# A two-layer graph network: the second layer's projection in fp32 instead of three fp16 products

## The chip, the core and the metric

One Trainium2 chip, of which the kernel uses one core. The metric is the device time of one execution in microseconds (us), the median of three runs. TensorE is PE in the rows (PEld its weight loads), VectorE is DVE, ScalarE is ACT, GpSimd is POOL, SyncE is SP.

## What is computed

4096 nodes with 512 features, a dense 4096 x 4096 adjacency matrix of 0 and 1, and two layers, each on the ReLU of a layer norm of its input, each added to its input:

```python
h = jnp.maximum(_layernorm(x, axis=-1), 0.0)
x = x + _L0_gnn_ref(h, adj, W, a_src, a_dst)        # attention over neighbours, 8 heads of 64
h = jnp.maximum(_layernorm(x, axis=-1), 0.0)
# layer 1
mask = (adj > 0).astype(x.dtype)
deg = jnp.sum(mask, axis=1, keepdims=True)
agg = mask @ h / jnp.maximum(deg, 1.0)
combined = jnp.concatenate([h @ W_self + b_self, agg @ W_nb + b_nb], axis=-1)
x = x + jax.nn.relu(combined @ W_comb + b_comb)
```

The kernel folds layer 1's weights ahead of time: `W_self @ W_comb[:512]` and `W_nb @ W_comb[512:]`, two fused matrices of 512 x 512. A row of h is multiplied by both. The first product, with the fused bias, is kept as the node's own part; the second is what the mask sums up over neighbours.

## The kernel before

It works in five stages, each a block of its own with a barrier behind it. 128 rows of nodes make a tile; there are 32.

- **Mask and first projection** (lines 158 to 376): the adjacency matrix is read, turned into bytes, transposed on TensorE and stored; beside it each tile is normalised, transposed and multiplied by W in fp32: `h0T` and `WT` are fp32, 4 products of 128x512 a tile at line 374 and 4 of 16 columns at line 376, after 4 fp32 transposes at line 368.
- **Values** (lines 419 to 566): for each of 8 heads the values are scaled on VectorE (`value`, line 508), cut into a high and a low fp16 half (ScalarE line 560; VectorE, `rest`, line 516) and stored (SP, line 435). In between, TensorE fuses the weights: transposes of Wp (line 463), the bias (line 468), 16 fp32 products of 128x512 (line 473), twice. ScalarE copies the results out at fixed places in its loop over the heads (`copied`, line 545: the transposed Wp at heads 1 and 5, the fused matrix at 3 and 7). The fused matrix is stored in `w_parts`, as an fp16 high part (scaled by 64) and an fp16 low part that VectorE makes by subtraction (`weights_rest`, line 523, once behind head 4 and once at the end). The second round of TensorE's transposes waits for the first of these (`w_lo_ready`). Last, VectorE adds the bias row (line 539).
- **Attention** (lines 626 to 814): 32 rounds of masked attention; TensorE is fed by ScalarE and VectorE, and SP loads a row of scores (`srow`), blocks of mask and values. It holds the greater part of the time and isn't touched.
- **Second layer's projection** (lines 853 to 1055): blocks of 8 tiles. VectorE adds the attention's output to x (line 893), takes statistics (line 897) and makes a block's coefficients (`coefficients`, lines 904 to 922), in two halves for the first block. ScalarE normalises a tile (`normalise`, line 983) twice, once as fp32 `h1` and once as the fp16 high part `h1_parts[..., 0]`; VectorE subtracts to get the fp16 low part (`h1_rest`, line 940). TensorE transposes both parts, 8 transposes of 128x128 (line 1030), ScalarE copies the 1024 columns back (`transposed`, line 990), and TensorE does the products (line 1042): for each of two matrices and 4 chunks of 128 features, high by high, high by low, low by high. The own part `sf` goes out through VectorE (line 929) and SP (line 868), the neighbours' part is cut into `gh` (ScalarE, line 995) and `gl` (VectorE, line 932), both kept in SBUF.
- **Aggregation** (lines 1068 to 1125): 2048 matmuls of the mask by `gh` and `gl`, 128x512 each.

The order within a stage is written out by hand for each engine, and semaphores tie the engines together. In the projection TensorE does the transposes of tile t+1 and then the products of tile t; the products of a tile wait for its copied transposes and for the evictions of tile t-2. VectorE's order per tile is two steps of the next block's residual (in the first four tiles of a block), the subtraction for tile t+2, then the evictions of tile t:

```python
if ahead or k < KB - 2:
    h1_rest(b * KB + k + 2, k)
products_out(b, k)
```

Of the kernel before, what the change touches and what calls it, by code (L numbers as in the profile page):

```python
# [4 lines left out]
F32 = mybir.dt.float32  # L5
# [21 lines left out]
HSCALE = 2.0 ** 8  # L27
WSCALE = 2.0 ** 6
# [13 lines left out]
def build(nc, x, adj, W, a_src, a_dst, W_self, b_self, W_nb, b_nb, W_comb, b_comb, out):  # L42
# [27 lines left out]
    with whole:  # L70
# [13 lines left out]
        identh = sb(whole, "identh", [P, P], FP16)  # L84
# [19 lines left out]
        w_parts = fused[:, 0:2 * FC, :].bitcast(FP16).rearrange("p k (s f) -> p k s f", s=2)  # L104
# [9 lines left out]
        with ExitStack() as ctx:  # L114
# [43 lines left out]
            with nc.Block() as block:  # L158
# [17 lines left out]
                def _(pool):  # L176
# [3 lines left out]
                    nc.gpsimd.memset(identh[:], 0.0).then_inc(ident_set, 1)  # L180
                    pool.wait_ge(ident_set, 3)
                    for m in (identf, identb, identh):
                        nc.gpsimd.affine_select(out=m[:], in_=m[:], compare_op=ALU.not_equal, fill=1.0, base=0,
                                                pattern=[[-1, P]], channel_multiplier=1).then_inc(ident_set, 1)
# [147 lines left out]
                def _(pe):  # L332
                    pe.wait_ge(ident_set, 6)
# [51 lines left out]
        with ExitStack() as ctx:  # L385
# [20 lines left out]
            b_in, wide, fused_ps, fused_copied, w_lo_ready = (sem(n) for n in ("b_in", "wide", "fused_ps", "fused_copied", "w_lo_ready"))  # L406
# [12 lines left out]
            with nc.Block() as block:  # L419
# [32 lines left out]
                def _(pe):  # L452
# [3 lines left out]
                    for i in range(2):  # L456
                        pe.wait_ge(wp_in[i], 16)
                        if i:
                            pe.wait_ge(fused_copied, 2)
                            pe.wait_ge(w_lo_ready, 1)  # L460
# [17 lines left out]
                def _(dve):  # L478
# [40 lines left out]
                    def weights_rest(i):  # L519

                        dve.wait_ge(fused_copied, 2 * i + 2)
                        ks = slice(i * FC, (i + 1) * FC)
                        nc.vector.scalar_tensor_tensor(out=w_parts[:, ks, 1, :], in0=PS[:, B_W:B_W + FC, :], scalar=WSCALE,
                                                       in1=w_parts[:, ks, 0, :], op0=ALU.mult, op1=ALU.subtract).then_inc(w_lo_ready, 1)

                    value(0, 0)
                    value(0, 1)
                    for h in range(H):
# [6 lines left out]
                        if h == 4:  # L535
                            weights_rest(0)
                    weights_rest(1)
# [4 lines left out]
                def _(act):  # L542
                    def copied(dst, b0, banks, done, scale=1.0):
                        act.wait_ge(fused_ps, done)
                        nc.scalar.activation(dst, PS[:, b0:b0 + banks, :], ACT.Copy, scale=scale).then_inc(fused_copied, 1)
# [8 lines left out]
                    for h in range(H):  # L554
# [8 lines left out]
                        if h == 3:  # L563
                            act.wait_ge(dg_out, 32)
                            copied(w_parts[:, 0:FC, 0, :], B_W, FC, 2, WSCALE)
                        if h == 5:
                            copied(WpT[:], B_W, FC, 3)
                        if h == 7:
                            copied(w_parts[:, FC:2 * FC, 0, :], B_W, FC, 4, WSCALE)
# [261 lines left out]
        with ExitStack() as ctx:  # L831
            UNSCALE = 1.0 / (HSCALE * WSCALE)
            h1 = sb(ctx, "h1", [P, 2, F], F32)
            h1_parts = sb(ctx, "h1_parts", [P, 2, 2, F], FP16)
            h1T = sb(ctx, "h1T", [P, 2, 2 * FC, P], FP16)
# [8 lines left out]
            x1_ready, st1, sd1_ready, ln_ready, h1_ready, h1_lo_ready, hT_ps, hT_ready, both_ps, self_ready, gh_ready, gl_ready = (  # L844
                sem(n) for n in ("x1_ready", "st1", "sd1_ready", "ln_ready", "h1_ready", "h1_lo_ready", "hT_ps", "hT_ready",
# [7 lines left out]
            with nc.Block() as block:  # L853
# [33 lines left out]
                def _(dve):  # L887
# [11 lines left out]
                    def coefficients(b, e, k0=0, k1=KB):  # L899
# [20 lines left out]
                        ln(5, nc.vector.tensor_scalar(tmp1[:, ks], tmp1[:, ks], -0.5 * HSCALE, 1.5 * HSCALE, ALU.mult, ALU.add))  # L920
# [4 lines left out]
                    def products_out(b, k):  # L925
# [3 lines left out]
                        nc.vector.scalar_tensor_tensor(out=sf[:, k % 2], in0=PS[:, 2 + k % 2, :], scalar=UNSCALE, in1=bias_row,  # L929
                                                       op0=ALU.mult, op1=ALU.add).then_inc(self_ready, 1)  # L930
                        dve.wait_ge(gh_ready, t + 1)
                        nc.vector.scalar_tensor_tensor(out=gl[:, bass.ds(t, 1)].rearrange("p o f -> p (o f)"), in0=PS[:, 4 + k % 2, :],
                                                       scalar=GSCALE * UNSCALE, in1=gh[:, bass.ds(t, 1)].rearrange("p o f -> p (o f)"),
                                                       op0=ALU.mult, op1=ALU.subtract).then_inc(gl_ready, 1)

                    def h1_rest(t, k):

                        dve.wait_ge(h1_ready, t + 1)
# [212 lines left out]
```

## Time and profile before

| | us |
|---|---|
| median of 3 runs | 2036.05 (2033.49 to 2040.35) |
| the profiled execution's own time | 2043.31 |
| its span, first to last instruction | 2041.3 |
| TensorE busy | 1873.0 (92%) |
| VectorE busy | 1358.7 (67%) |
| ScalarE busy | 1173.5 (57%) |
| stage of the values | about 315 to 410 |
| first to last product of the second layer's projection | 1401.06 to 1589.3 |
| aggregation, 2048 matmuls | from 1593.10 |

The share of busy time is a mean over stages with different limits, so the timeline and the windows are read stage by stage. A row of the timeline has its start in us from the span's start, its length, engine, line and instruction; consecutive instructions of a kind are merged (x24), and a bracket tells how long the engine was idle before and what released it. A matmul's own record (0.38 us for 512 columns of fp16) is longer than the step from one to the next, since they overlap. In the windows a row gives the stretch, its length, then each engine's busy time with the count of instructions.

### The profile page before, as it was taken

How to read it: one execution, taken by the hardware profiler on the slowest of the kernel's cores; microseconds unless marked ns; L12 is line 12 of the kernel's file. 1: busy time of each engine (PE TensorE's matmuls, PEld its weight loads, DVE VectorE, ACT ScalarE, POOL GpSimd, SP SyncE). 2: the span in 40 equal slices, each digit the busy share in tenths (PEclk: the TensorE clock that was granted, in tenths of full speed). 3: DMA queues.
4: the chain of work that ended last, by engine and by line, in shares of the span. 5: the costliest groups of instructions: out<-in, count | busy, mean ns of one | idle time of the engine just before them, and what ended most of it. 6: DMA issues, size and time to landing. Idle time of an engine off the chain costs nothing. (4 is left out here: it accounts for less than half of the span.)

```text
span 2041.3 us, 49362 instructions
## 1 busy us (share of the span) xinstructions
PE 1873.0 (92%) x21320; PEld 1438.1 (70%) x21320; DVE 1358.7 (67%) x1596; ACT 1173.5 (57%) x1378; POOL 24.8 (1%) x50
## 2 busy tenths in 40 slices
PE   2688885579999999999999999995999999999999
PEld 2466662279999999999999999993444444444444
DVE  5777877979999999999999999976663111011011
ACT  0466664488898899889889888963554000000000
POOL 0000001000000000000000000000000000000000
PEclk9999996789999999999999999997999999999999
DMA  9799974693233533344333333328532332333310
GB/s 308 258 345 337 351 269 156 259 312 104 83 105 104 178 92 104 104 125 145 104 88 99 104 99 88 104 87 265 175 129 88 125 105 89 104 104 92 100 63 21
DMA packets 190605, 304.75 MB, mean 149 GB/s; under 512 B 14368, under 2 KB 100640, under 8 KB 189536
## 3 DMA queue, kind: packets, MB, share of 16 engines
q1 hardware_dynamic: 141968, 252.60, 38.2%
q10 hardware_dynamic: 43552, 33.56, 5.0%
q0 software_dynamic: 5040, 18.09, 2.6%
q8 instruction: 15, 0.25, 0.0%
q14 instruction: 30, 0.25, 0.0%
HBM read 235.68 MB, written 68.55 MB: 149 GB/s over the span
## 5 line engine op out<-in xcount | busy, mean ns | idle before, releaser
L802 PE MATMUL PS<-vt,mp 128*128 128x130 f16 x8192 | 958.2, 219 | 17.4 <-DVE mm L739 17.4
L804 PE MATMUL PS<-vt,mm 128*128 128x130 f16 x8192 | 958.2, 220 | 0.0
L681 ACT ACTIVATE stp<-srow,bias_j 128x1024 fp8e4<-128x1024 f32 x768 | 805.7, 1144 | 91.0 <-DVE o_sb L771 82.4
L802 PEld LDWEIGHTS PS<-vt,mp 128*128 128x128 fp8e4 x8192 | 802.8, 98 | 18.2 <-issue 18.2
L804 PEld LDWEIGHTS PS<-vt,mm 128*128 128x128 fp8e4 x8192 | 791.7, 97 | 0.0
L733 DVE TENSOR_TENSOR mp<-stp,region 128x1024 int32<-128x1024 int32 x256 | 313.0, 1222 | 64.5 <-PE PS L804 32.6
L739 DVE TENSOR_TENSOR mm<-mp,region 128x1024 int32<-128x1024 int32 x256 | 311.8, 1218 | 0.0
L1110 DVE SCALAR_TENSOR_TENSOR fin<-PS,rdeg,xs 128x512 f32<-128x512 f32 x32 | 24.0, 751 | 400.7 <-PE PS L1096 400.7
L1096 PE MATMUL PS<-gh,m1a 128*128 128x512 f16 x512 | 195.1, 381 | 3.8 <-DVEq L1103 3.8
L717 DVE TENSOR_SCALAR stp<-srow,negd_j 128x1024 uint8<-128x1024 f32 x256 | 191.3, 747 | 6.2 <-DMA srow<-s_rows_dram 6.2
L1096 PE MATMUL PS<-gl,m1a 128*128 128x512 f16 x512 | 195.1, 381 | 0.0
L1096 PE MATMUL PS<-gh,region 128*128 128x512 f16 x512 | 194.0, 379 | 0.0
L1096 PE MATMUL PS<-gl,region 128*128 128x512 f16 x512 | 194.0, 379 | 0.0
L1042 PE MATMUL PS<-fused,h1T 128*128 128x512 f16 x768 | 173.7, 384 | 0.0
L374 PE MATMUL PS<-WT,h0T 128*128 128x512 f32 x256 | 120.9, 616 | 24.2 <-ACT h0T L319 24.2
L1042 PEld LDWEIGHTS PS<-fused,h1T 128*128 128x128 f16 x768 | 74.5, 99 | 85.7 <-issue 4.0
L324 ACT ACTIVATE stage<-PS 128x1024 uint8<-128x1024 bf16 x128 | 120.6, 1035 | 9.2 <-DMA maskT_dram<-stage 9.2
L374 PEld LDWEIGHTS PS<-WT,h0T 128*128 128x128 f32 x256 | 47.2, 194 | 79.0 <-issue 71.6
L1096 PEld LDWEIGHTS PS<-gh,m1a 128*128 128x128 fp8e4 x512 | 50.3, 98 | 65.2 <-issue 5.4
L1096 PEld LDWEIGHTS PS<-gl,m1a 128*128 128x128 fp8e4 x512 | 50.3, 98 | 60.9 <-issue 1.1
L1096 PEld LDWEIGHTS PS<-gh,region 128*128 128x128 fp8e4 x512 | 50.1, 98 | 60.4
L1096 PEld LDWEIGHTS PS<-gl,region 128*128 128x128 fp8e4 x512 | 50.1, 98 | 60.4
(125 smaller groups left out, 1253.8 us busy)
## 6 DMA issues: line engine op xcount, KB each, us to landing
vt<-vals_dram SPq DMA_DIRECT2D x256, 260.0 KB, 2.7
adj_in<-in_adj_dram SPq DMA_DIRECT2D x32, 2048.0 KB, 10.1
vals_dram<-parts SPq DMA_DIRECT2D x8, 2080.0 KB, 6.7
region<-in_x_dram SPq DMA_DIRECT2D x8, 2048.0 KB, 10.7
maskT_dram<-stage ACTq DMA_DIRECT2D x32, 512.0 KB, 8.2
srow<-s_rows_dram SPq DMA_DIRECT2D x32, 512.0 KB, 4.5
region<-maskT_dram SPq DMA_DIRECT2D x16, 1024.0 KB, 9.1
xs<-x_self_dram POOLq DMA_DIRECT2D x32, 512.0 KB, 4.2
```

Of the source, the lines that this page charges most:

```text
L324: nc.scalar.activation(stage[:, q % 2, 2 * c:2 * c + 2, :], bank16(c, BF16).rearrange("p (t i) -> p t i", t=2), ACT.Copy, scale=ONE8).then ...
L374: nc.tensor.matmul(PS[:, B_H, :], h0T[:, q % 2, k, :], WT[:, k, :], start=k == 0, stop=k == FC - 1)
L681: last = nc.scalar.activation(stp[:, n % SRING, j, :].bitcast(FP8), srow[:, r % 2, :], ACT.Relu, bias=bias_j[:, h, t:t + 1], scale=BIG, sa ...
L717: nc.vector.tensor_scalar(stp[:, n % SRING, GA, :], srow[:, r % 2, :], negd_j[:, h, t:t + 1], ONE8, ALU.is_gt, ALU.mult).then_inc(dve_step ...
L733: nc.vector.tensor_tensor(words(mp[:, n % RING]), words(stp[:, n % SRING]), words(mt[:, b % 2, g * GJ:(g + 1) * GJ, :]), ALU.bitwise_and). ...
L739: nc.vector.tensor_tensor(words(mm[:, n % RING]), words(mp[:, n % RING]), words(mt[:, b % 2, g * GJ:(g + 1) * GJ, :]), ALU.bitwise_xor).th ...
L802: nc.tensor.matmul(PS[:, k, 0:VP], mp[:, g % RING, j, ks].bitcast(FP8), vt[:, t, 0:VP], start=first, stop=not first, skip_group_check=True)
L804: last = nc.tensor.matmul(PS[:, k, VP:VALW], mm[:, g % RING, j, ks].bitcast(FP8), vt[:, t, VP:VALW], start=False, stop=True, skip_group_ch ...
L1042: last = nc.tensor.matmul(PS[:, bank + k % 2, :], h1T[:, k % 2, hp * FC + c, :], w_parts[:, i * FC + c, wp, :], start=c == 0 and hp == wp, ...
L1096: ins = nc.tensor.matmul(PS[:, ti, :], m1_[:, j, ti * P:(ti + 1) * P].bitcast(FP8), g_[:, j, :], start=j == 0 and g_ is gh, stop=j == NT - ...
L1110: nc.vector.scalar_tensor_tensor(out=fin[:, ti % 2], in0=PS[:, ti, :], scalar=rdeg[:, bass.ds(t, 1)], in1=xs[:, ti, 1, :], op0=ALU.mult, o ...
```

## The change

The fused weights are kept whole in fp32 in `fused`, the normalised tile only as the fp32 `h1`. Both halves, their scales and the unscaling go, and so do ScalarE's second activation, VectorE's two subtractions (`h1_rest`, `weights_rest`), the semaphores `h1_lo_ready` and `w_lo_ready`, and the fp16 identity. TensorE transposes 4 fp32 chunks of a tile and does 8 products of fp32 by fp32.

```diff
...
@@ -84 +81,0 @@
-        identh = sb(whole, "identh", [P, P], FP16)
@@ -104 +100,0 @@
-        w_parts = fused[:, 0:2 * FC, :].bitcast(FP16).rearrange("p k (s f) -> p k s f", s=2)
@@ -180,3 +176,2 @@
-                    nc.gpsimd.memset(identh[:], 0.0).then_inc(ident_set, 1)
-                    pool.wait_ge(ident_set, 3)
-                    for m in (identf, identb, identh):
+                    pool.wait_ge(ident_set, 2)
+                    for m in (identf, identb):
@@ -333 +328 @@
-                    pe.wait_ge(ident_set, 6)
+                    pe.wait_ge(ident_set, 4)
...
@@ -460 +454,0 @@
-                            pe.wait_ge(w_lo_ready, 1)
@@ -519,7 +512,0 @@
-                    def weights_rest(i):
-                        dve.wait_ge(fused_copied, 2 * i + 2)
-                        ks = slice(i * FC, (i + 1) * FC)
-                        nc.vector.scalar_tensor_tensor(out=w_parts[:, ks, 1, :], in0=PS[:, B_W:B_W + FC, :], scalar=WSCALE,
-                                                       in1=w_parts[:, ks, 0, :], op0=ALU.mult, op1=ALU.subtract).then_inc(w_lo_ready, 1)
@@ -535,3 +521,0 @@
-                        if h == 4:
-                            weights_rest(0)
-                    weights_rest(1)
@@ -543 +527 @@
-                    def copied(dst, b0, banks, done, scale=1.0):
+                    def copied(dst, b0, banks, done):
@@ -545 +529 @@
-                        nc.scalar.activation(dst, PS[:, b0:b0 + banks, :], ACT.Copy, scale=scale).then_inc(fused_copied, 1)
+                        nc.scalar.activation(dst, PS[:, b0:b0 + banks, :], ACT.Copy).then_inc(fused_copied, 1)
@@ -565 +549 @@
-                            copied(w_parts[:, 0:FC, 0, :], B_W, FC, 2, WSCALE)
+                            copied(fused[:, 0:FC, :], B_W, FC, 2)
@@ -569 +553 @@
-                            copied(w_parts[:, FC:2 * FC, 0, :], B_W, FC, 4, WSCALE)
+                            copied(fused[:, FC:2 * FC, :], B_W, FC, 4)
@@ -832 +815,0 @@
-            UNSCALE = 1.0 / (HSCALE * WSCALE)
@@ -834,2 +817 @@
-            h1_parts = sb(ctx, "h1_parts", [P, 2, 2, F], FP16)
-            h1T = sb(ctx, "h1T", [P, 2, 2 * FC, P], FP16)
+            h1T = sb(ctx, "h1T", [P, 2, FC, P], F32)
...
@@ -920 +902 @@
-                        ln(5, nc.vector.tensor_scalar(tmp1[:, ks], tmp1[:, ks], -0.5 * HSCALE, 1.5 * HSCALE, ALU.mult, ALU.add))
+                        ln(5, nc.vector.tensor_scalar(tmp1[:, ks], tmp1[:, ks], -0.5, 1.5, ALU.mult, ALU.add))
@@ -929,2 +911 @@
-                        nc.vector.scalar_tensor_tensor(out=sf[:, k % 2], in0=PS[:, 2 + k % 2, :], scalar=UNSCALE, in1=bias_row,
-                                                       op0=ALU.mult, op1=ALU.add).then_inc(self_ready, 1)
+                        nc.vector.tensor_tensor(sf[:, k % 2], PS[:, 2 + k % 2, :], bias_row, ALU.add).then_inc(self_ready, 1)
@@ -933 +914 @@
-                                                       scalar=GSCALE * UNSCALE, in1=gh[:, bass.ds(t, 1)].rearrange("p o f -> p (o f)"),
+                                                       scalar=GSCALE, in1=gh[:, bass.ds(t, 1)].rearrange("p o f -> p (o f)"),
@@ -936,7 +916,0 @@
-                    def h1_rest(t, k):
-                        dve.wait_ge(h1_ready, t + 1)
-                        dve.wait_ge(hT_ps, t + 1)
-                        nc.vector.tensor_tensor(h1_parts[:, k % 2, 1], h1[:, k % 2], h1_parts[:, k % 2, 0],
-                                                ALU.subtract).then_inc(h1_lo_ready, 1)
@@ -951,2 +924,0 @@
-                            if ahead or k < KB - 2:
-                                h1_rest(b * KB + k + 2, k)
@@ -961,3 +932,0 @@
-                        if k0 == 0:
-                            h1_rest(0, 0)
-                            h1_rest(1, 1)
@@ -982,4 +951,2 @@
-                        for h1_ in (h1[:, k % 2], h1_parts[:, k % 2, 0]):
-                            last = nc.scalar.activation(h1_, x1[:, e, k], ACT.Relu, bias=nmr1[:, e, k:k + 1],
-                                                        scale=rstd1[:, e, k:k + 1])
-                        last.then_inc(h1_ready, 1)
+                        nc.scalar.activation(h1[:, k % 2], x1[:, e, k], ACT.Relu, bias=nmr1[:, e, k:k + 1],
+                                             scale=rstd1[:, e, k:k + 1]).then_inc(h1_ready, 1)
@@ -990 +957 @@
-                        nc.scalar.activation(h1T[:, p % 2], bank16(p % 2, FP16).rearrange("p (k c) -> p k c", k=2 * FC), ACT.Copy).then_inc(hT_ready, 1)
+                        nc.scalar.activation(h1T[:, p % 2], PS[:, p % 2, :].rearrange("p (k c) -> p k c", k=FC), ACT.Copy).then_inc(hT_ready, 1)
@@ -996 +963 @@
-                                             scale=GSCALE * UNSCALE).then_inc(gh_ready, 1)
+                                             scale=GSCALE).then_inc(gh_ready, 1)
@@ -1027 +994 @@
-                        pe.wait_ge(h1_lo_ready, t + 1)
+                        pe.wait_ge(h1_ready, t + 1)
@@ -1029,3 +996,2 @@
-                        for c in range(2 * FC):
-                            last = nc.tensor.transpose(bank16(k % 2, FP16)[:, c * P:(c + 1) * P],
-                                                       h1_parts[:, k % 2, c // FC, c % FC * P:(c % FC + 1) * P], identh[:])
+                        for c in range(FC):
+                            last = nc.tensor.transpose(PS[:, k % 2, c * P:(c + 1) * P], h1[:, k % 2, c * P:(c + 1) * P], identf[:])
@@ -1040,5 +1006,2 @@
-                                for hp, wp in ((0, 0), (0, 1), (1, 0)):
-                                    last = nc.tensor.matmul(PS[:, bank + k % 2, :], h1T[:, k % 2, hp * FC + c, :],
-                                                            w_parts[:, i * FC + c, wp, :],
-                                                            start=c == 0 and hp == wp, stop=c == FC - 1 and hp == 1)
+                                last = nc.tensor.matmul(PS[:, bank + k % 2, :], h1T[:, k % 2, c, :], fused[:, i * FC + c, :],
+                                                        start=c == 0, stop=c == FC - 1)
```

In TensorE's queue at the opening of the projection, before (two tiles' products, with `h_parts` the fp16 halves):

```order
L1030 MATMUL PS<-identh,h_parts 128x128 x8
L1035 REGISTER_ALU
L1036 REGISTER_ALU
L1042 MATMUL PS<-fused,h1T 128x512 x24
L1030 MATMUL PS<-identh,h_parts 128x128 x8
L1035 REGISTER_ALU
L1042 MATMUL PS<-fused,h1T 128x512 x24
```

and now (`h` is the fp32 tile):

```order
L997 MATMUL PS<-identf,h 128x128 x4
L1001 REGISTER_ALU
L1002 REGISTER_ALU
L1006 MATMUL PS<-fused,h1T 128x512 x8
L997 MATMUL PS<-identf,h 128x128 x4
L1001 REGISTER_ALU
L1006 MATMUL PS<-fused,h1T 128x512 x8
```

Each tile has 4 transposes instead of 8, and 8 products instead of 24, in the same places.

VectorE's queue there, before; the first rows end the coefficients of the first half block, the last are tile 0's share of the loop:

```order
L922 SCALAR_TENSOR_TENSOR nmr<-mv,rstd 128x4
L940 TENSOR_TENSOR h_parts<-h,h_parts 128x512 x2
L893 TENSOR_TENSOR region<-region 128x512
...
L893 TENSOR_TENSOR region<-region 128x512
L897 BN_STATS stats<-region 128x6
L893 TENSOR_TENSOR region<-region 128x512
L897 BN_STATS stats<-region 128x6
L940 TENSOR_TENSOR h_parts<-h,h_parts 128x512
L929 SCALAR_TENSOR_TENSOR sf<-PS,fused 128x512
L932 SCALAR_TENSOR_TENSOR gl<-PS,gh 128x512
```

and now:

```order
L904 SCALAR_TENSOR_TENSOR nmr<-mv,rstd 128x4
L875 TENSOR_TENSOR region<-region 128x512
L879 BN_STATS stats<-region 128x6
...
L875 TENSOR_TENSOR region<-region 128x512
L879 BN_STATS stats<-region 128x6
L875 TENSOR_TENSOR region<-region 128x512
L879 BN_STATS stats<-region 128x6
L911 TENSOR_TENSOR sf<-PS,fused 128x512
L913 SCALAR_TENSOR_TENSOR gl<-PS,gh 128x512
```

The subtractions that stood ahead of the second half block's residual, and ahead of each tile's evictions, are gone.

VectorE's queue at the end of the stage of the values, before:

```order
L516 SCALAR_TENSOR_TENSOR parts<-parts,val 128x32x65
L508 TENSOR_TENSOR val<-region,bm 128x32x64
L510 COPY val<-bm 128x32
L516 SCALAR_TENSOR_TENSOR parts<-parts,val 128x32x65 x3
L523 SCALAR_TENSOR_TENSOR fused<-PS,fused 128x4x512
L539 TENSOR_TENSOR fused<-fused,bc_row 128x512
```

and now:

```order
L510 SCALAR_TENSOR_TENSOR parts<-parts,val 128x32x65
L502 TENSOR_TENSOR val<-region,bm 128x32x64
L504 COPY val<-bm 128x32
L510 SCALAR_TENSOR_TENSOR parts<-parts,val 128x32x65 x3
L523 TENSOR_TENSOR fused<-fused,bc_row 128x512
```

Only the addition of the bias row is left behind the last three halves.

## Rows read from the trace of the kernel before

**Rows 1.** Windows: busy of PE, PEld, DVE, ACT, POOL; clock; DMA share; GB/s.

```profile
160.00:310.00 150.00, 133.28 (x1009) 89.84 (x1006) 114.95 (x137) 99.92 (x119) 0.00 (x0) 0.99 0.91 312
...
1432.00:1578.00 146.00, 145.97 (x831) 72.59 (x832) 77.51 (x158) 75.48 (x106) 0.00 (x0) 1.00 0.38 133
...
1593.10:2037.00 443.90, 443.87 (x2048) 200.71 (x2048) 44.72 (x62) 0.00 (x0) 17.17 (x32) 1.00 0.29 90
```

**Rows 2.** TensorE's timeline, second layer: start, length, line, tiles, [idle before].

```profile
1398.72 1.03 PE L1030 MATMUL PS<-identh,h_parts 128*128 128x128 f16 x8 [17.90 <-DVE h_parts L940]
...
1401.06 6.09 PE L1042 MATMUL PS<-fused,h1T 128*128 128x512 f16 x24
...
1411.02 1.03 PE L1030 MATMUL PS<-identh,h_parts 128*128 128x128 f16 x8 [3.88 <-DVE h_parts L940]
...
1411.85 7.52 PE L1042 MATMUL PS<-fused,h1T 128*128 128x512 f16 x24
...
1419.65 5.34 PE L1042 MATMUL PS<-fused,h1T 128*128 128x512 f16 x24
...
1432.04 0.62 PE L1030 MATMUL PS<-identh,h_parts 128*128 128x128 f16 x8 [1.41 <-DVE h_parts L940]
...
1573.16 5.34 PE L1042 MATMUL PS<-fused,h1T 128*128 128x512 f16 x24
...
1578.34 0.61 PE L1030 MATMUL PS<-identh,h_parts 128*128 128x128 f16 x8
...
1578.79 10.52 PE L1042 MATMUL PS<-fused,h1T 128*128 128x512 f16 x48
...
1593.10 0.38 PE L1096 MATMUL PS<-gh,m1a 128*128 128x512 f16 x1 [3.79 <-DVEq L1103]
```

**Rows 3.** fp32 matmuls: page, costliest groups; last row TensorE's timeline.

```profile
L374 PE MATMUL PS<-WT,h0T 128*128 128x512 f32 x256 | 120.9, 616 | 24.2 <-ACT h0T L319 24.2
...
L374 PEld LDWEIGHTS PS<-WT,h0T 128*128 128x128 f32 x256 | 47.2, 194 | 79.0 <-issue 71.6
...
L368 PE MATMUL PS<-identf,h 128*128 128x128 f32 x128 | 19.6, 276 | 3.1 <-ACT h L316 3.1
...
391.21 13.90 PE L473 MATMUL PS<-Wc,WpT 128*128 128x512 f32 x32
```

**Rows 4.** Timelines of ScalarE and VectorE in the projection's opening.

```profile
1396.37 0.81 ACT L983 ACTIVATE h<-region,nmr,rstd 128x512 f32<-128x512 f32 x1 [1.39 <-DVE nmr L922]
...
1399.80 1.02 ACT L990 ACTIVATE h1T<-PS 128x1024 f16<-128x1024 f16 x1 [0.50 <-PE PS L1030]
...
1399.93 0.68 DVE L893 TENSOR_TENSOR region<-region 128x512 f32<-128x512 f32 x1
...
1407.28 0.16 DVE L922 SCALAR_TENSOR_TENSOR nmr<-mv,rstd 128x4 f32<-128x4 f32 x1
...
1427.45 0.69 DVE L929 SCALAR_TENSOR_TENSOR sf<-PS,fused 128x512 f32<-128x512 f32 x1 [3.49 <-DMA x_self_dram<-sf]
```

**Rows 5.** Timelines of VectorE, then ScalarE, end of the stage of values.

```profile
380.85 2.28 DVE L523 SCALAR_TENSOR_TENSOR fused<-PS,fused 128x2048 f16<-128x2048 f32 x1
...
398.90 6.79 DVE L516 SCALAR_TENSOR_TENSOR parts<-parts,val 128x2080 f16<-128x2080 f16 x3
...
409.26 0.68 DVE L539 TENSOR_TENSOR fused<-fused,bc_row 128x512 f32<-128x512 f32 x1
...
378.29 3.83 ACT L560 ACTIVATE parts<-val 128x2080 f16<-128x2080 f32 x2 [4.14 <-DMA vals_dram<-parts]
...
386.96 1.88 ACT L545 ACTIVATE WpT<-PS 128x2048 f32<-128x2048 f32 x1 [4.83 <-PE PS L463]
...
416.10 2.19 ACT L681 ACTIVATE stp<-srow,bias_j 128x1024 fp8e4<-128x1024 f32 x2 [8.59 <-DMA srow<-s_rows_dram]
```

**Rows 6.** Windows, DMA in last two columns, end of the stage of values.

```profile
398.00:400.00 2.00, 2.00 (x6) 0.95 (x5) 2.00 (x3) 1.43 (x1) 0.00 (x0) 1.00 0.00 0
...
410.00:412.00 2.00, 0.00 (x0) 0.00 (x0) 0.00 (x0) 0.00 (x0) 0.00 (x0) 0.50 1.16 399
```

More of the change, by code:

```diff
@@ L26 @@
 ONE8 = 56.0
-HSCALE = 2.0 ** 8
-WSCALE = 2.0 ** 6
 SLOPE = 0.2
@@ L405, in build @@
             val_ready, hi_ready, lo_ready = (sem(n) for n in ("val_ready", "hi_ready", "lo_ready"))
-            b_in, wide, fused_ps, fused_copied, w_lo_ready = (sem(n) for n in ("b_in", "wide", "fused_ps", "fused_copied", "w_lo_ready"))
+            b_in, wide, fused_ps, fused_copied = (sem(n) for n in ("b_in", "wide", "fused_ps", "fused_copied"))
             wp_in = [sem(f"wp_in{i}") for i in range(2)]
@@ L842, in build @@
             nmr1 = sb(ctx, "nmr1", [P, 2, KB], F32)
-            x1_ready, st1, sd1_ready, ln_ready, h1_ready, h1_lo_ready, hT_ps, hT_ready, both_ps, self_ready, gh_ready, gl_ready = (
-                sem(n) for n in ("x1_ready", "st1", "sd1_ready", "ln_ready", "h1_ready", "h1_lo_ready", "hT_ps", "hT_ready",
+            x1_ready, st1, sd1_ready, ln_ready, h1_ready, hT_ps, hT_ready, both_ps, self_ready, gh_ready, gl_ready = (
+                sem(n) for n in ("x1_ready", "st1", "sd1_ready", "ln_ready", "h1_ready", "hT_ps", "hT_ready",
                                  "both_ps", "self_ready", "gh_ready", "gl_ready"))
```

## The prediction

> **What bounds the kernel now.** I read the profile from the end backwards. The first view, busy time by stretch, says which engine fills each stage [rows 1]. In the stage that is changed (the second layer's normalisation and projection, 1388 to 1593 us) TensorE is busy 145.97 of 146.00 us, VectorE 77.51 and ScalarE 75.48, and the granted clock is 1.00, so of its two levels 2.4 GHz. The aggregation behind it is TensorE again, 443.87 of 443.90 us. So in this stage time is TensorE's own work, and the relief on VectorE and ScalarE is worth nothing while TensorE still has more to do than either.
>
> The second view is TensorE's order of time [rows 2]. A tile of 128 rows is 8 transposes and 24 products. From 1573.16 to 1578.79 is one full step, 5.63 us; the transposes take 1578.79 - 1578.34 = 0.45, the products the other 5.18, or 0.216 each. 28 such steps lie between 1419.65 and 1578.79 (159.14 us = 28 x 5.63 + 1.5, the 1.5 being one wait at 1432.04). The opening is less tidy: tile 0's products at 1401.06, a gap of 3.88 us ahead of 1411.02, tile 1's products from 1411.85 taking 7.52 where a steady tile's record has 5.34, at the lower clock that followed the gap. The last products end at 1578.79 + 2 x 5.18 = 1589.15.
>
> The third view gives the price of whole fp32 operands, which the kernel has elsewhere [rows 3]. The first layer's projection has 4 products of 128x512 a tile, 128 in all, and the trace has 256 records of them: **two records per fp32 product**. In the fusion of the weights 32 such records in a row last 13.90 us. A record's own 0.59 us (the mean of 0.616 holds slow ones) is mostly overlap, so the step is (13.90 - 0.59) / 31 = 0.429 us, a product 0.859. Against the half-precision step of 0.216 that is the time of four products, where the kernel now does three.
>
> **The change part by part.** *The products.* 32 tiles x 24 half-precision products go, 32 x 8 fp32 products come: per tile 16 x 0.429 = 6.87 us instead of 5.18. The 8 fp16 transposes become 4 of fp32. Those exist in the first layer too: 128 records, 19.6 us busy in 32 groups of 4, 0.61 a group with 0.276 for the last, so (0.61 - 0.276) / 3 = 0.11 a step [rows 3] and 0.44 a tile, as before. The new step is 6.87 + 0.44 = **7.31 us**, 1.68 more than 5.63.
>
> The weight loads behind these products also differ: an fp32 one takes 0.194 us [rows 3]. All these records, each with its load, stand back to back in this trace at 0.429, so a load fits under the record ahead of it, and I charge nothing. At a change from transposes to products a load of 0.19 has only a record of 0.11 above it; nothing to 0.1 us a tile, up to 3 us in all, is kept for the range. The Trainium skill ("TensorE: Matmul & The Clock Gate", section on the weight-path perf modes) says that the fast weight load is on only where the type is not FP32. The rows bear that out (0.194 here); by that rule, with the loads not covered at all, the case would be the third rival below.
>
> *VectorE and ScalarE in this stage.* The subtraction that made the low half (one of 0.69 us a tile), the second normalising activation (0.81) and half of the 1024-element copy go. They lay under TensorE's 5.63 and are worth nothing in the steady part. Work left on them per tile is well under half of 7.31 [rows 1].
>
> *The opening of this stage.* Here the removed work is on the path, so I follow the queue. ScalarE's first activation of tile 0 starts at 1396.37; at present the second one, tile 1's two and the subtractions put off the transposes to 1398.72 and the copy to 1399.80 [rows 4]. Now the transposes can go at 1397.2, right behind the first activation. About 1.1 us (as 1398.72 to 1399.80) later comes the copy, half of the present 1.02 us and a little, 0.6; with 0.2 us until TensorE starts (1399.80 + 1.02 to 1401.06) tile 0's products start at 1399.1. They last 6.87 plus what the lower clock costs: between 0.75 (tile 0 now, 6.09 against 5.34) and 2.18 (tile 1 now, 7.52 against 5.34); I take 1.7, nearer the second, as an fp32 product holds more of the same passes. End 1407.7.
>
> VectorE's second half of the first block began at 1399.93, since two subtractions that waited for ScalarE stood ahead of it, and gave its coefficients at 1407.44 [rows 4]. Without them it begins at 1396.3, 3.6 us sooner, and ends at 1403.8; ScalarE's copy and activation of tile 2 follow to 1405.3. That is ahead of 1407.7, so the gap of 3.88 is gone, and with it the second slow tile. Tile 1's products start at 1407.7 + 0.44 = 1408.1 instead of 1411.85.
>
> The wait of 1.5 at 1432.04 came from a subtraction behind an eviction of VectorE that sat 3.49 us for a store to land, until 1427.45 [rows 4]. That store stands in SP's queue behind a block of rows out and a block of attention in, which SP starts once the first mask has landed, at a moment that the change doesn't move; so I let it land as late as now. But tile 4's products, the first to need that eviction (ready at 1428.7), are due at 1408.1 + 3 x 7.31 = 1430.0, and the transposes no longer wait for VectorE. So it costs nothing by 1.3 us; if it lands later, up to 1.5 us comes back.
>
> Then 29 steps to tile 30 and two sets of products: 1408.1 + 29 x 7.31 + 2 x 6.87 = **1633.8** against 1589.15. The stage is 44.7 us longer. The rest of it (last evictions, the barrier, 3.8 us until the aggregation starts at 1593.10) is unchanged, as is the aggregation.
>
> *The stage of the values (315 to 410 us).* VectorE is packed there and loses two instructions of 2.28 us [rows 5]. The first, at 380.85, moves everything behind it 2.28 forward. It had also held back TensorE's second fusion: its transposes, now done just ahead of 386.96, no longer wait for that subtraction and fit under the 4.14 us in which ScalarE waits for a store, so ScalarE's copy goes right behind its halves at 378.29 + 3.83 = 382.1, and TensorE's 32 records end by 384.0 + 16.4 = 400.4 (13.90 plus 2.5 for the lower clock; an estimate between 0.75 and twice 2.18) instead of 405.1. The second, just ahead of 409.26, goes outright. VectorE's last three halves, now 398.90 to 405.69, end at 403.4, the bias row at 404.1 instead of 409.94: **up to 5.8 us**.
>
> What is late next is DMA. The first row of scores, asked for right behind the barrier, was there at 416.10 [rows 5]. The 16 engines moved nothing from 398 to 400 and still 399 GB/s from 410 to 412 [rows 6]: the last two stores of values, 2.08 MB each, whose moment of issue shifts by 2.28, not by 5.8. The scores stand behind them in the same queue. So I take **2.3 us**, the row of the instruction ahead of the store, and keep nothing and 5.8 as ends.
>
> *Nothing:* the fp16 identity on GpSimd at the very start (one short select, ahead of a stage whose DMA share is 0.91 [rows 1]), the two scales, and the two evictions of the weights, as long in either type.
>
> **Sum:** +44.7 - 2.3 = +42.4 us. The profiled execution took 2043.3 us (span 2041.3), 7.3 above the median of the three timed runs, 2036.05. So the profiled one of the changed kernel should show a span of 2083.7, and the median should be 2036.05 + 42.4 = **2078.5 us**, 2.1% slower. A measurement of this kernel can tell some 0.3%, 6 us, from no change.
>
> **The rivals.** *The hand-over gives all.* If the scores are not held by the stores, the values stage gives back 5.8 us and not 2.3: 2078.5 - 3.5 = 2075.0. For it: the transfers ahead are only partly in the same engines' way. Against: those 399 GB/s [rows 6].
>
> *The other side: one record a product.* If an fp32 product with these operands took one record of 0.429, TensorE would need 8 x 0.429 + 0.44 = 3.87 us a tile, below 5.63 and still above VectorE's and ScalarE's share, and 256 x 0.429 = 110 us would go from the forecast: 1968.6, faster by 67. It decides where a product costs under 0.65 us (5.18 / 8). Against it: two records for each of 128 products of the same form [rows 3]; nothing in the code asks for another form. The Trainium skill ("Perfetto Trace Analysis", section on engine utilization) halves TensorE's output rate for FP32_LOW_HIGH; read as the price of a whole product, that gives this case. The trace shows the halved rate, but twice per product.
>
> *Loads uncovered.* If each of the 512 loads of 0.19 us stood beside its record, 97 us more: 2176. Against: 0.429 from record to record with the load inside.
>
> *No change.* TensorE's 1.68 us a tile would have to be made up elsewhere; no row offers 42 us, and the built program does have 8 fp32 products per tile. Only if the stage were not TensorE's would it be 2034; [rows 1] exclude that almost.
>
> **How the numbers follow.** Forecast 0.81, hand-over 0.12, one record 0.03, loads 0.03, no change 0.01. Slower by over 0.3%: 0.96; within: 0.01; faster: 0.03. The range holds the first two: down to 2075.0 and 3.5 less for the spread of the runs (2033.5 to 2040.4), 2071; up to 2078.5 + 2.3 (no hand-over gain) + 3 (changes of load) + 1.5 (the store), 2086.
>
> **What would show it.** Right: 512 records of the changed line, 0.429 us from one to the next; steps of 7.3 us; no wait of TensorE between tile 0 and tile 2; the last products ending some 225 us after tile 1's begin; the attention stage starting 2 to 3 us sooner, with its first scores landing near 414 and the bias row done near 404. Wrong: 256 records, or steps over 7.5 us, a lower granted clock in the steady part, or waits of TensorE on VectorE there.

## The result, and the profile after

The changed kernel takes **2079.28 us** (median of 4 runs, 2078.45 to 2079.94) against 2036.51 us of the kernel before (median of 4). The ratio is 1.020, with a 95% interval of 1.0181 to 1.0218: 2.0% slower, inside the forecast range (2078.5, from 2071 to 2086). The profiled execution took 2079.92 us, its span is 2078.1.

First the windows of the projection's steady part (stretch, its length, busy time of PE, PEld, VectorE, ScalarE, GpSimd with counts, granted clock, DMA share, GB/s), to be read beside [rows 1]:

```profile
1420.00:1610.00 190.00, 190.00 (x521) 89.19 (x520) 64.05 (x138) 46.99 (x81) 0.00 (x0) 1.00 0.30 104
```

TensorE has no idle time, VectorE is busy for a third of the stretch, and the granted clock is 1.00, the higher level. The profile's groups of the changed line, the matmul and its weight loads:

```profile
L1006 PE MATMUL PS<-fused,h1T 128*128 128x512 f32 x512 | 226.1, 595 | 0.0
...
L1006 PEld LDWEIGHTS PS<-fused,h1T 128*128 128x128 f32 x512 | 95.3, 191 | 108.7 <-issue 108.7
```

There are 512 records for 256 products, and the loads stay at 0.19 us as in [rows 3]. TensorE's timeline through the stage answers to [rows 2]:

```profile
1389.88 1.97 PE L997 MATMUL PS<-identf,h 128*128 128x128 f32 x8 [16.41 <-ACT h L951]
1391.86 8.31 PE L1006 MATMUL PS<-fused,h1T 128*128 128x512 f32 x16
1400.02 0.60 PE L997 MATMUL PS<-identf,h 128*128 128x128 f32 x4
1400.45 7.03 PE L1006 MATMUL PS<-fused,h1T 128*128 128x512 f32 x16
1407.32 0.60 PE L997 MATMUL PS<-identf,h 128*128 128x128 f32 x4
1407.76 7.03 PE L1006 MATMUL PS<-fused,h1T 128*128 128x512 f32 x16
...
1605.02 7.03 PE L1006 MATMUL PS<-fused,h1T 128*128 128x512 f32 x16
1611.88 0.60 PE L997 MATMUL PS<-identf,h 128*128 128x128 f32 x4
1612.32 13.90 PE L1006 MATMUL PS<-fused,h1T 128*128 128x512 f32 x32
1629.99 0.59 PE L1059 MATMUL PS<-gh,m1a 128*128 128x512 f16 x1 [3.77 <-DVEq L1066]
```

From 1400.45 to 1612.32 there are 29 steps and nothing else: 211.87 / 29 = 7.306 us. A record's 0.592 us taken off, 16 of them stand at (7.03 - 0.59) / 15 = 0.429. Tile 0's products take 8.31 instead of 7.03, and no gap precedes tile 1's. The first of them ran at the lower clock, behind 16.41 us in which TensorE had been idle; two windows of the same columns:

```profile
1391.00:1393.00 2.00, 1.98 (x6) 1.10 (x6) 1.97 (x4) 0.60 (x1) 0.00 (x0) 0.50 1.05 387
...
1395.00:1397.00 2.00, 2.00 (x6) 0.82 (x5) 1.37 (x7) 0.55 (x2) 0.00 (x0) 1.00 1.19 292
```

The end of the stage of the values, in VectorE's, ScalarE's and TensorE's timelines, answers to [rows 5]. This execution was 5.09 us earlier than the profiled one of before when the stage began (309.82 against 314.91 us, VectorE's first instruction):

```profile
377.14 1.85 ACT L529 ACTIVATE WpT<-PS 128x2048 f32<-128x2048 f32 x1
...
379.05 16.43 PE L467 MATMUL PS<-Wc,WpT 128*128 128x512 f32 x32 [4.33 <-ACT WpT L529]
...
391.81 6.79 DVE L510 SCALAR_TENSOR_TENSOR parts<-parts,val 128x2080 f16<-128x2080 f16 x3
...
398.51 0.69 DVE L523 TENSOR_TENSOR fused<-fused,bc_row 128x512 f32<-128x512 f32 x1
...
408.92 16.73 ACT L665 ACTIVATE stp<-srow,bias_j 128x1024 fp8e4<-128x1024 f32 x16 [11.05 <-DMA srow<-s_rows_dram]
...
408.92 0.75 DVE L701 TENSOR_SCALAR stp<-srow,negd_j 128x1024 uint8<-128x1024 f32 x1 [9.72 <-DMA srow<-s_rows_dram]
...
415.35 0.27 PE L786 MATMUL PS<-vt,mp 128*128 128x130 f16 x1 [19.88 <-DVE mm L723]
```

Counted from the stage's beginning, the bias row is done at 398.51 + 0.69 - 309.82 = 89.4 us instead of 409.94 - 314.91 = 95.0, so 5.6 sooner, but the first scores are there at 99.1 instead of 101.2, only 2.1 sooner. The other 3.6 became waiting: VectorE, idle for 9.72 us ahead of its first use of the scores, had been idle for 6.15 there before:

```profile
416.10 0.75 DVE L717 TENSOR_SCALAR stp<-srow,negd_j 128x1024 uint8<-128x1024 f32 x1 [6.15 <-DMA srow<-s_rows_dram]
```

So the time goes by stages, in the two profiled executions (each stage from VectorE's first instruction in it, or TensorE's first matmul where named):

| | before | after | difference |
|---|---|---|---|
| until the stage of the values | 314.91 | 309.82 | -5.09 |
| from there to the attention's first matmul | 107.61 | 105.53 | -2.08 |
| from there to the projection's first instruction | 966.21 | 966.03 | -0.18 |
| projection, to the aggregation's first matmul | 204.37 | 248.61 | **+44.24** |
| aggregation to the end of the span | 448.2 | 448.1 | -0.1 |

The first line is not the change's. In the nine profiles of this study the first stage ends anywhere from 304.5 to 314.9 us, with kernels of either kind at both ends (before 314.9, and 304.5 and 306.8 for two kernels with its code in that stage; after 309.8, with 305.5, 305.8 and 309.7 to 310.0 for its relatives). It is why the span grew by only 36.8: without it the other lines give 44.24 - 2.08 - 0.18 - 0.1 = 41.9. The medians lie 42.8 apart.

### The profile page after: what moved, and what is told of

The parts are those of the page before. It is cut to its first block and busy times, and to the rows that moved or that the text cites. A ratio compares the mean times of both kernels' runs of the same rounds, so it can differ in the third digit from the quotient of the medians.

```text
span 2078.1 us, 48493 instructions
## 1 busy us (share of the span) xinstructions
PE 1926.7 (93%) x20936; PEld 1458.7 (70%) x20936; DVE 1333.6 (64%) x1562; ACT 1137.5 (55%) x1346; POOL 24.3 (1%) x48
## 5 line engine op out<-in xcount | busy, mean ns | idle before, releaser
L1006 PE MATMUL PS<-fused,h1T 128*128 128x512 f32 x512 | 226.1, 595 | 0.0
L1006 PEld LDWEIGHTS PS<-fused,h1T 128*128 128x128 f32 x512 | 95.3, 191 | 108.7 <-issue 108.7
L911 DVE TENSOR_TENSOR sf<-PS,fused 128x512 f32<-128x512 f32 x32 | 22.1, 691 | 150.0 <-PE PS L1006 141.4
L962 ACT ACTIVATE gh<-PS 128x512 f16<-128x512 f32 x32 | 19.1, 597 | 171.5 <-PE PS L1006 171.5
## 6 DMA issues: line engine op xcount, KB each, us to landing
adj_in<-in_adj_dram SPq DMA_DIRECT2D x32, 2048.0 KB, 10.4
```

The lines of the kernel that those rows point to most:

```text
L911: nc.vector.tensor_tensor(sf[:, k % 2], PS[:, 2 + k % 2, :], bias_row, ALU.add).then_inc(self_ready, 1)
L1006: last = nc.tensor.matmul(PS[:, bank + k % 2, :], h1T[:, k % 2, c, :], fused[:, i * FC + c, :], start=c == 0, stop=c == FC - 1)
```

## The experiments

**The values' hand-over.** VectorE's two instructions and TensorE's wait for the first were put back into the changed kernel, as an addition of zero times PSUM, which changes no value:

```diff
+                            pe.wait_ge(w_lo_ready, 1)
...
+                        nc.vector.scalar_tensor_tensor(out=fused[:, ks, :], in0=PS[:, B_W:B_W + FC, :], scalar=0.0,
+                                                       in1=fused[:, ks, :], op0=ALU.mult, op1=ALU.add).then_inc(w_lo_ready, 1)
...
+                        if h == 4:
+                            weights_rest(0)
+                    weights_rest(1)
```

> The changed kernel, with the two 2.28 us instructions of VectorE and TensorE's wait for the first of them put back into the stage of the values (they add zero times PSUM to the fused weights, so nothing is left out). The projection stays in fp32. The theory (hand-over held by the two last stores of values, 2.3 us): the attention's first matmul is 2.3 us later than in the changed kernel, counted from the first store of values, and the time is 2 to 3 us above 2079.3. The rival (the whole gain of 5.8 is handed over): 5 to 6 us later and 2085. A third (the stage's end does not matter): no shift.

The time was 2082.3 us (2078.6 to 2086.3), too wide to size 2 us. The profile does: the stage of the values began at 305.48, and TensorE's timeline has

```profile
413.53 0.27 PE L797 MATMUL PS<-vt,mp 128*128 128x130 f16 x1 [17.35 <-DVE mm L734]
```

which is 108.05 us into it, 2.5 later than the changed kernel's 105.53, while the bias row ends 6.2 later (95.54 against 89.38). Over all profiles with VectorE's two instructions the attention starts 107.4 to 108.2 us into the stage, over all without them at 105.5 to 106.4. So about 2 us are handed over, and the rival with 5.8 is out.

**What holds the hand-over.** The first load of scores was started from ScalarE's queue, past the stores of values in SP's:

```diff
-                    load_srow(0)
...
+                    act.dma_start(srow[:, 0, :], s_rows[0, 0].unsqueeze(0).to_broadcast([P, IB])).then_inc(srow_ld[0], 16)
```

> The changed kernel, with the attention stage's first load of scores started from ScalarE's DMA queue instead of SP's, where it stands behind the last stores of values. It tests what holds the hand-over. The theory in its first form (the order of the one queue holds it): the scores land 2 to 4 us sooner, and the attention's first matmul comes up to 3.5 us sooner, 102 to 103.5 us behind the start of the stage of the values instead of 105.5. The rival (the 16 engines are full, whichever queue asks): no more than 1 us sooner. A third: the block of mask or the values land later and take over the wait.

The time was 2079.1 us. Its timeline, the issue and ScalarE's first use:

```profile
395.09 0.40 ACTq L679 DMA_DIRECT2D srow<-s_rows_dram  x1
...
405.26 19.86 ACT L664 ACTIVATE stp<-srow,bias_j 128x1024 fp8e4<-128x1024 f32 x19 [11.55 <-DMA srow<-s_rows_dram]
```

10.2 us lie between them, against 9.4 in the changed kernel (issue at 399.48, use at 408.92), and the attention begins 105.9 us into the stage, no sooner than in the changed kernel. So it is not the order of SP's queue. The windows of the same run show the engines occupied across it, at some 400 GB/s for the first 4 us, in which the last store was under way, and then, by the order of issue, with the scores, the first mask and the first values:

```profile
396.00:398.00 2.00, 0.00 (x0) 0.00 (x0) 0.00 (x0) 0.00 (x0) 0.00 (x0) 0.50 1.02 399
398.00:400.00 2.00, 0.00 (x0) 0.00 (x0) 0.00 (x0) 0.00 (x0) 0.00 (x0) 0.50 1.14 401
400.00:402.00 2.00, 0.00 (x0) 0.00 (x0) 0.00 (x0) 0.00 (x0) 0.00 (x0) 0.50 0.90 182
402.00:404.00 2.00, 0.00 (x0) 0.00 (x0) 0.00 (x0) 0.00 (x0) 0.00 (x0) 0.50 0.78 260
```

The traces hold one thing more. These are the issues of the last store of values and of the first scores on SP's queue, in the kernel before and in the changed one, and the last store in this run:

```profile
405.72 0.32 SPq L435 DMA_DIRECT2D vals_dram<-parts  x1
410.23 0.32 SPq L633 DMA_DIRECT2D srow<-s_rows_dram  x1
...
398.63 0.32 SPq L430 DMA_DIRECT2D vals_dram<-parts  x1
399.48 0.32 SPq L617 DMA_DIRECT2D srow<-s_rows_dram  x1
...
394.24 0.32 SPq L430 DMA_DIRECT2D vals_dram<-parts  x1
```

The scores were asked for 4.5 us behind the last store before, and 0.85 us behind it in the other two. ScalarE's first use came 10.4, 10.3 and 11.0 us behind that store, and 10.2 to 11.1 in all nine profiles. So asking sooner brought the scores no sooner: they came a nearly fixed time behind the last store, and its issue moved from 90.8 to 88.8 us into the stage, which is the 2 us handed over. This fits full engines, but no run changed the stores themselves, so that they hold the scores is not shown by an experiment.

**The relief on VectorE and ScalarE.** The changed kernel, with the halves of a tile made again and waited for, but not used by the products (ScalarE's copy keeps its shorter form):

```diff
-                        nc.scalar.activation(h1[:, k % 2], x1[:, e, k], ACT.Relu, bias=nmr1[:, e, k:k + 1],
...
+                        for h1_ in (h1[:, k % 2], h1_parts[:, k % 2, 0]):
+                            last = nc.scalar.activation(h1_, x1[:, e, k], ACT.Relu, bias=nmr1[:, e, k:k + 1],
...
+                                h1_rest(b * KB + k + 2, k)
...
-                        pe.wait_ge(h1_ready, t + 1)
+                        pe.wait_ge(h1_lo_ready, t + 1)
```

> The changed kernel, with ScalarE's second activation and VectorE's subtraction back in the projection stage; TensorE's transposes wait for the subtraction again, but take the fp32 tile, so the fp16 halves are made and not used. The theory (the relief is worth something only in the opening): steps of 7.31 us as in the changed kernel; tile 0's products start some 2 us later, and tile 1's 3 to 4 us later, counted from the first coefficients, so the time is 3 to 5 us above 2079.3. The rival (the relief of VectorE and ScalarE is what holds the steady step at 7.31): steps of 7.6 us and more, and 2090 or above.

The time was 2081.2 us (2079.1 to 2083.6), 1.9 above the changed kernel where 3 to 5 were expected, but its own runs spread by 4.5. TensorE's timeline:

```profile
1395.10 8.41 PE L1021 MATMUL PS<-fused,h1T 128*128 128x512 f32 x16
1405.15 0.67 PE L1012 MATMUL PS<-identf,h 128*128 128x128 f32 x4 [1.63 <-DVE h_parts L922]
1405.65 7.03 PE L1021 MATMUL PS<-fused,h1T 128*128 128x512 f32 x16
1412.52 0.60 PE L1012 MATMUL PS<-identf,h 128*128 128x128 f32 x4
```

Counted from the projection's first instruction, tile 0's products start at 12.25 (changed kernel 10.48), tile 1's at 22.80 (19.07), and the last end at 248.57 (244.84). The whole difference, 3.73, is made in the opening, with the wait of 1.63 for VectorE in it; the steps stay at 7.31. The rival, by which the relief holds the steady step, is out.

**Four half-precision products.** The kernel before, with low by low as well:

```diff
-                                for hp, wp in ((0, 0), (0, 1), (1, 0)):
+                                for hp, wp in ((0, 0), (0, 1), (1, 0), (1, 1)):
...
```

> The kernel before with a fourth half-precision product, low by low, in each chunk: 32 instead of 24 a tile. Nothing is left out. The theory (a whole fp32 product costs TensorE the time of four half-precision ones, and the two further records explain the whole of the steady step): 32 x 0.2157 + 0.45 = 7.35 us a step, 0.04 above the changed kernel's 7.31; with the opening as in the kernel before, the time is that of the run with the halves put back, 2081 to 2084. The rival (a whole fp32 product is dearer or cheaper than its passes): a step away from 7.3 by more than 0.1.

TensorE's timeline:

```profile
1505.90 7.07 PE L1042 MATMUL PS<-fused,h1T 128*128 128x512 f16 x32
1512.81 0.61 PE L1030 MATMUL PS<-identh,h_parts 128*128 128x128 f16 x8
1513.26 7.07 PE L1042 MATMUL PS<-fused,h1T 128*128 128x512 f16 x32
```

A step is 1513.26 - 1505.90 = 7.36 us, and the last products end 249.97 us into the stage, against 248.57 for fp32 with the same opening: 31 steps of 0.045. So in TensorE's time a whole fp32 product is four half-precision ones, within 1%. The time was 2086.5 us (ratio 1.0253, 1.0233 to 1.0272), 2.5 above the expectation's upper end. The expectation had taken the run with the halves back as its measure, but that run has not VectorE's two instructions in the stage of the values, and this one has: its attention begins 107.4 us into that stage, against 105.8 there. Counted from the kernel before it fits: the last products come 249.97 - 200.58 = 49.4 us later, and with the 2037.0 of the kernel before, run beside it, that gives 2086.4.

**The opening by itself.** The kernel before, with the subtraction on GpSimd:

```diff
+                @block.gpsimd
+                def _(pool):
+                    with pool.Fori(0, NT // 2) as tp:
+                        for k in range(2):
+                            t = tp * 2 + k
+                            pool.wait_ge(h1_ready, t + 1)
+                            pool.wait_ge(hT_ps, t + 1)
+                            nc.gpsimd.tensor_tensor(h1_parts[:, k, 1], h1[:, k], h1_parts[:, k, 0],
+                                                    ALU.subtract).then_inc(h1_lo_ready, 1)
...
-                            if ahead or k < KB - 2:
-                                h1_rest(b * KB + k + 2, k)
...
-                        if k0 == 0:
-                            h1_rest(0, 0)
-                            h1_rest(1, 1)
```

> The kernel before (three fp16 products), with the subtraction that makes a tile's low half on GpSimd instead of VectorE. It tests the opening by itself: nothing is left out, and TensorE's work is as before. The theory (VectorE's queue in the opening cost TensorE a gap of 3.9 us, 2.2 us at the lower clock, and later the wait of 1.5 us on a store): steps stay at 5.63 us, the gap ahead of tile 1's products shrinks or goes, the wait near tile 4 goes, and the time falls 4 to 8 us below the kernel before, to 2029 to 2032. The rival (the opening's gap comes from something else, such as the coefficients' own chain or a transfer): no change, 2036. If GpSimd's subtraction is slower than 4 us a tile it shows as waits of TensorE in every step.

The time was 2029.5 us (ratio 0.9969, 0.9956 to 0.9982), 5.5 below the kernel before by the medians and 6.3 by the ratio, as expected. TensorE's timeline, then a row of VectorE's:

```profile
1392.44 6.05 PE L1040 MATMUL PS<-fused,h1T 128*128 128x512 f16 x24
1398.86 0.62 PE L1028 MATMUL PS<-identh,h_parts 128*128 128x128 f16 x8 [0.37 <-POOL h_parts L893]
1399.31 5.34 PE L1040 MATMUL PS<-fused,h1T 128*128 128x512 f16 x24
...
1419.02 5.34 PE L1040 MATMUL PS<-fused,h1T 128*128 128x512 f16 x24 [2.66 <-DVE gl L942]
```

```profile
1417.58 0.69 DVE L939 SCALAR_TENSOR_TENSOR sf<-PS,fused 128x512 f32<-128x512 f32 x1 [8.92 <-DMA x_self_dram<-sf]
```

The gap ahead of tile 1 is 0.37 instead of 3.88, and tile 1's products take 5.34 instead of 7.52, though GpSimd needs 1.15 us (median) for what VectorE did in 0.69. One part of the expectation missed: the wait near tile 4 did not go but grew from 1.41 to 2.66, since TensorE now comes sooner to a store that lands when it did. The stage is 4.2 us shorter (last products 196.41 us into it instead of 200.58), 1.3 to 2.1 less than the medians and the ratio give; where the rest lies is not shown.

**One record a product.** The changed kernel with both operands as float32r:

```diff
-            h1T = sb(ctx, "h1T", [P, 2, FC, P], F32)
+            h1T = sb(ctx, "h1T", [P, 2, FC, P], mybir.dt.float32r)
+            wr = sb(ctx, "wr", [P, 2 * FC, F], mybir.dt.float32r)
...
+                    for i in range(2):
+                        nc.scalar.activation(wr[:, i * FC:(i + 1) * FC, :], fused[:, i * FC:(i + 1) * FC, :],
+                                             ACT.Copy).then_inc(wr_ready, 1)
...
-                                last = nc.tensor.matmul(PS[:, bank + k % 2, :], h1T[:, k % 2, c, :], fused[:, i * FC + c, :],
+                                last = nc.tensor.matmul(PS[:, bank + k % 2, :], h1T[:, k % 2, c, :], wr[:, i * FC + c, :],
```

> The changed kernel with the projection's two operands as float32r, the type of reduced precision: ScalarE rounds the transposed tile as it copies it, and rounds the fused weights once into a tile of their own at the stage's start. What falls away is the low part of the operands beyond that type. It tries the rival of one record a product. If the two records of 0.429 us are the price of whole operands, the reduced type should have fewer or shorter ones: one record of 0.216 gives TensorE 8 x 0.216 + 0.44 = 2.2 us a tile, so VectorE becomes the bound at 3.0 to 3.3 us a tile (0.69 x 2 for the evictions, 1.37 for a residual and its statistics, 0.4 for coefficients), and the time is 1945 to 1960. One record of 0.429: 3.9 a tile, 1970. If the type changes nothing: 512 records of 0.429 and 2079.

The time was **1970.2 us** (ratio to the kernel before 0.9673, 0.9647 to 0.970). A step late in the stage, weight loads and products:

```profile
1500.76 1.69 PEld L1011 LDWEIGHTS PS<-wr,h1T 128*128 128x128 f32 x8
1500.78 2.10 PE L1011 MATMUL PS<-wr,h1T 128*128 128x512 f32 x8
...
1502.72 0.60 PE L1002 MATMUL PS<-identf,h 128*128 128x128 f32 x4
```

It is 256 records instead of 512, one a product, and 1502.72 - 1500.78 = 1.94 us for 8 of them, 0.243 each. A tile costs TensorE 2.3 us. The time alone would have fitted the expectation's other branch, one record of 0.429 and 1970; the records rule that out. It is above the 1945 to 1960 expected for the short record, and the waits in the stage say why:

```profile
PE PS L1011 <- DVE gl L915: 29.9, 6, 14.7
...
DVE sf L913 <- DMA x_self_dram<-sf: 19.2, 3, 13.3
```

TensorE waits 29.9 us for VectorE, and VectorE 19.2 us for the stores of the own part, 13.3 of them once, until 38.9 us into the stage: the store of [rows 4], which landed 38.7 us into it, again.

**Room for the stores.** The same with four buffers for the own part:

```diff
-            sf = sb(ctx, "sf", [P, 2, F], F32)
+            sf = sb(ctx, "sf", [P, 4, F], F32)
...
-                        dve.wait_ge(sf_out[k % 2], (b * (KB // 2) + k // 2 + 1) * 16)
+                        dve.wait_ge(sf_out[k % 4], (b * (KB // 4) + k // 4 + 1) * 16)
```

> The float32r kernel with four instead of two buffers for the own part that VectorE evicts and SP stores. What falls away is as in that run, the low part beyond the type. In the float32r run VectorE waited 19.2 us for such stores in the projection stage, 13.3 of it once, and TensorE 29.9 us for VectorE. The theory (with TensorE's work down to 2.3 us a tile, the opening is held by a store behind two transfers of 2 MB): with two tiles more of room some 5 to 8 us of it goes, so 1962 to 1966. The rival (the next transfer, the load of the block after, or VectorE's own 3 us a tile take the wait over): 1 us or nothing, 1969.

The time was **1958.2 us** (1956.7 to 1960.2, ratio 0.9615, 0.9598 to 0.9632), 3.9% below the kernel before and 12.0 below the run above, where some 5 to 8 were expected. The waits of the stage:

```profile
PE PS L1013 <- DVE gl L917: 21.2, 11, 4.4
...
DVE sf L915 <- DMA x_self_dram<-sf: 5.6, 1, 5.6
```

VectorE's wait for the stores falls by 13.6 us and TensorE's for VectorE by 8.7. The stage, from VectorE's first instruction to the aggregation's first matmul, takes 127.2 us instead of 138.3, so 11.1 of the 12.0 are made in it.

## Why the prediction was right, and where it was not

- *Two records a product, 0.429 each, four passes where there were three.* Right: 512 records at 0.429, a step of 7.306 against the 7.31 forecast, and four half-precision products give 7.36. The Trainium skill ("FP8 and Floating Point Precision", section on TensorE's precision) says that a true fp32 product is four passes of high and low parts; the trace agrees by the two records of twice 0.216 and by that run.
- *Transposes as long as before.* Right: 1612.32 - 1611.88 = 0.44.
- *Weight loads covered.* Right: 0.19 us each, no idle time of TensorE. The 0 to 3 us kept for the change from transposes to products did not appear.
- *The relief is worth something only in the opening.* Right, and tested: 3.7 us of the opening come back with the halves, and the step doesn't move. Tile 0's products began 10.48 us into the stage against 10.4 forecast. The loss to the lower clock was a mis-sized term: 1.28 us (8.31 against 7.03) and not 1.7. Tile 1's began at 19.07 instead of 19.4.
- *The store behind tile 4's products costs nothing, by 1.3 us.* Right, by 1.0: VectorE waits 8.60 us until 1420.09, the same 38.7 us into the stage as before (1427.45 - 1388.73), its second eviction ends at 1421.4, and tile 4's products start at 1422.37. In the run with GpSimd and in the two with float32r, too, VectorE's wait for that store ends 38.2 to 38.9 us into the stage. The row of VectorE:

```profile
1420.09 0.69 DVE L911 TENSOR_TENSOR sf<-PS,fused 128x512 f32<-128x512 f32 x1 [8.60 <-DMA x_self_dram<-sf]
```

- *The stage 44.7 us longer.* It is 44.2.
- *The values: up to 5.8 us, of which 2.3 are handed over.* The two amounts are right (5.6 and 2.1). Of the reason one step failed: "The scores stand behind them in the same queue". On another queue they came no sooner. What held is the other half, that the shift is that of the last store's issue (2.28 forecast, 2.0 measured), with the scores a nearly fixed 10.3 to 10.4 us behind it.
- *The sum against the profiled execution.* This was the weakest comparison: a span of 2083.7 was forecast and 2078.1 came, because the first stage alone differs by up to 10 us from one execution to another. The median, forecast from the same differences, was off by 0.8. That it came so close is partly luck: the runs of the kernel before spread over 7 us, and the stages of the profiles add up to 41.9 where the sum had 42.4.
- The rival *one record a product* was wrong for this change and right as a mechanism: with the reduced type the trace has one record a product, 0.243 us from start to start where whole fp32 has two of 0.429, and the kernel is 66 us faster than before. The Trainium skill ("FP8 and Floating Point Precision", the same section) has "FP32 reduced precision" read 4 bytes and truncate them to FP22. If float32r is that type, the single record agrees.
- *Loads uncovered* was wrong for whole fp32, where a load of 0.19 stands under a record of 0.429. Under the short records of float32r a load of 0.188 has little more than its own length above it, and the step is 0.243 where half precision has 0.216; whether the load makes that 0.027 was not tested.

## What to carry to other kernels

Count the records of a matmul in the trace, not the calls in the code: a whole fp32 product was two records, each twice as long from start to start, so replacing three half-precision products by one whole one added a third to TensorE's work on them, and taking other engines' work away could not pay for it where TensorE had no idle time. Such relief is worth what the wait that ends last says: here some microseconds in a stage's opening and at a hand-over, and at the hand-over DMA kept more than half of it. When the bound itself falls (one record of reduced fp32), look at once at what was hidden: here a store that had cost nothing became a wait of 13 us, of which two more buffers left 5.6.

## What the runs showed of the hardware that was not expected

- The first stage, which reads 67 MB of adjacency and kept the DMA engines at a share of 0.91 from 160 to 310 us [rows 1], differs by up to 10 us between executions (304.5 to 314.9 us in nine profiles), while the attention stays within 966.0 to 967.2 us and the aggregation within 446.5 to 449.3. What makes it differ was not looked for.
- A float32r product of 128x512 stands at 0.243 us, not at the 0.216 of half precision, with weight loads of 0.188 against 0.098.
- The first row of scores took 9.4 us to land from SP's queue and 10.2 from ScalarE's when asked for 0.85 us behind a store of 2.08 MB, and 5.9 in the kernel before, when asked for 4.5 us behind it; the median over all 32 such loads is 4.4.
- GpSimd subtracts a tile of 128x512 in 1.15 us (median), where VectorE takes 0.69.
